# Function tables loaded by early first uses, and a new order at the start of an attention layer

## The edit

ScalarE evaluates a function from a table that has to be loaded when another set of functions was in use before. The change adds a helper `table(f)`, a one-column activation on a tile of its own, in three places of each image: Sqrt at the start of `layer1` ahead of its waits, Exp behind the third tile of the last chunk but one, and Sqrt behind the last exponential. TensorE now projects the first tile of the first chunk before it sums that chunk's squares, and the second tile before the second chunk's. VectorE writes the fill of the running maximum (`kmx`) behind the first normalisation.

```diff
+    warm = sb("warm", [P, 1], f32)
...
-              "x1_half", "r_tanh"]
+              "x1_half", "r_tanh", "tables"]
...
+            normalized(0)
             od.at(i * OD_STEPS)
             od.inc(nc.vector.memset(kmx, -3.0e38))
             od.wait()
-            normalized(0)
             for n in range(2):
                 summed(n)
...
+        def table(f):
+            nc.scalar.activation(warm[:, :], small[:, 2:3], f).then_inc(s("tables"), 1)
+
         def layer1(i):
 
+            act.wait_ge(s("tables"), 3 * i + 1)
+            table(ACT.Sqrt)
             for t in range(2):
                 act.wait_ge(s(f"xt_out{t}"), (min(i + 2, ni) if isinstance(i, int) else i + 1) * (16 * NC) + OPEN)
             act.wait_ge(s("gn_var1"), i + 1)
...
                     if t == 1 and n + 1 < NC:
                         root(n + 1)
+                    if t == 2 and n + 1 == NC - 1:
+                        act.wait_ge(s("tables"), 3 * i + 2)
+                        table(ACT.Exp)
...
                 nc.scalar.activation(ek[u], ekx[u], ACT.Exp).then_inc(s(f"ek_ready{u}"), 1)
+                if n == NC - 1:
+                    act.wait_ge(s("tables"), 3 * i + 3)
+                    table(ACT.Sqrt)
...
-            sums(0)
             for n in range(NC):
                 pe.wait_ge(s("an_ready"), i * NC + n + 1)
...
                     ins.then_inc(s("qkv_tile"), 1)
-                    if t == 0 and n + 1 < NC:
+                    if t == 0 and n == 0:
+                        sums(0)
+                    if t == (1 if n == 0 else 0) and n + 1 < NC:
                         sums(n + 1)
```

## What the kernel has to compute

```python
# layer 0
x = x + conv(_gn(x), w_off, b_off, w_conv)      # bilinear samples at learned offsets, times sigmoid(mask)
# layer 1, on _gn(x)
n = jnp.maximum(jnp.linalg.norm(x, axis=1, keepdims=True), EPS)
xn = x / n * g1 * c ** 0.5
qkv = jnp.einsum('oc,bchw->bohw', w_qkv, xn)
q = softmax(q, axis=-2) * scale                 # over the 32 dimensions of a head
k = softmax(k, axis=-1)                         # over the pixels and 4 memory keys
context = jnp.einsum('bhdn,bhen->bhde', k, v)
out = jnp.einsum('bhde,bhdn->bhen', context, q)
o = jnp.einsum('oc,bchw->bohw', w_out, out) + b_out[None, :, None, None]
x = x + _rms_norm(o, g2)
```

## Where the time went without the edit

| | |
|---|---|
| time, median of 3 runs | 4103.31 us (4101.28 to 4112.4) |
| profiled execution, its own time | 4107.46 us |
| its span | 4105.7 us |
| TensorE (PE) busy | 3722.1 us, 91% |
| VectorE (DVE) busy | 2998.4 us, 73% |
| ScalarE (ACT) busy | 2412.3 us, 59% |
| the chain of work that ended last | PE 70%, DVE 19%, ACT 6%, issue 4% |
| L1663, projections to q, k, v (PE) | 371.2 us, 9% of the chain |
| L1651, sums of squares (PE) | 2% of the chain |

### Profiler output for the unedited kernel

The page is one execution under the profiler, slowest core; times in us unless marked ns, Lnnn a source line. Parts: engine busy times, 40 slices in busy tenths (PEclk is TensorE's granted clock), DMA queues, the critical chain, the costliest instruction groups (busy, mean ns, idle before and its releaser), DMA issues.

```text
span 4105.7 us, 86323 instructions
## 1 busy us (share of the span) xinstructions
PE 3722.1 (91%) x34785; PEld 3073.6 (75%) x34785; DVE 2998.4 (73%) x6101; ACT 2412.3 (59%) x5061; POOL 11.9 (0%) x21
## 2 busy tenths in 40 slices
PE   4899979998899988999979999799997999889996
PEld 2688858887588876888758886688866888679974
DVE  7877758777587766877677776787757777576756
ACT  4665556665566546665565665666646656465545
POOL 1000000000000000000000000000000000000000
PEclk9999989999899999999999999999999999899998
DMA  3333205332053320533115331243302433023311
GB/s 131 123 111 103 77 1 167 113 110 75 6 173 109 111 67 24 176 112 106 48 44 168 108 106 39 83 138 116 101 27 99 140 107 98 20 91 94 95 37 42
DMA packets 314305, 379.37 MB, mean 92 GB/s; under 512 B 20142, under 2 KB 251054, under 8 KB 313614
## 3 DMA queue, kind: packets, MB, share of 16 engines
q1 hardware_dynamic: 313898, 373.76, 28.3%
HBM read 304.81 MB, written 68.88 MB: 91 GB/s over the span
## 4 chain that ended last, share of the span: by engine, by line
PE 70%; DVE 19%; ACT 6%; issue 4%; DMA 0%; DVEq 0%; SPq 0%; POOL 0%; ACTq 0%; POOLq 0%
PE bank L1513 30%; PE bank L1560 15%; PE bank L1663 9%; PE bank L1426 5%; PE bank L1484 3%; DVE work L811 2%; PE bank L1492 2%; DVE work L788 2%; PE bank L1651 2%; ACT work L1199 1%; PE bank L1409 1%; DVE x L847 1%; DVE work L694 1%; DVE work L796 1%; ACT work L1159 1%
## 5 line engine op out<-in xcount | busy, mean ns | idle before, releaser
L1513 PE MATMUL bank<-work,wt 128*128 128x256 f16 x13824 | 1724.0, 272 | 2.3 <-DVE work L811 2.3
L1513 PEld LDWEIGHTS bank<-work,wt 128*128 128x128 f16 x13824 | 1327.6, 97 | 132.5 <-DVE work L811 4.5
L811 DVE TENSOR_TENSOR work<-bank,work 128x360 f16<-128x360 f32 (+1 forms) x1536 | 848.2, 552 | 302.8 <-ACT work L1180 295.8
L1180 ACT ACTIVATE work<-bank 128x360 f16<-128x360 f32 (+1 forms) x1536 | 747.2, 487 | 462.0 <-PE bank L1560 438.4
L1560 PE MATMUL bank<-work 128*128 128x180 f16 (+1 forms) x9216 | 1005.0, 246 | 1.8 <-issue 0.8
L1560 PEld LDWEIGHTS bank<-work 128*128 128x128 f16 x9216 | 774.3, 97 | 64.6 <-issue 33.8
L1166 ACT ACTIVATE work<-work 128x512 f16<-128x512 f32 (+1 forms) x640 | 375.4, 587 | 397.6 <-DVE work L788 396.8
L788 DVE SCALAR_TENSOR_TENSOR work<-work,bank 128x512 f32<-128x512 f32 (+1 forms) x640 | 401.5, 627 | 239.6 <-ACT work L1159 229.6
L1159 ACT ACTIVATE work<-bank,small 128x512 f32<-128x512 f32 (+1 forms) x640 | 411.1, 642 | 277.5 <-PE bank L1484 273.5
L796 DVE SCALAR_TENSOR_TENSOR work<-work 128x512 f16<-128x512 f32 (+1 forms) x640 | 405.5, 634 | 50.6 <-ACT work L1166 45.2
L1663 PE MATMUL bank<-wqkvt,work 128*128 128x384 f32 x1024 | 371.2, 518 | 0.0
(11 more groups left out here) (160 smaller groups left out, 3423.7 us busy)
## 6 DMA issues: line engine op xcount, KB each, us to landing
work<-xt_scratch SPq DMA_DIRECT2D x1536, 128.0 KB
x<-in_x_dram SPq DMA_DIRECT2D x64, 512.0 KB, 5.4
xt_scratch<-work SPq DMA_DIRECT2D x128, 256.0 KB, 4.0
out_dram<-x SPq DMA_DIRECT2D x64, 512.0 KB, 3.0
work<-in_x_dram SPq DMA_DIRECT2D x56, 512.0 KB, 4.7
work<-in_x_dram SPq DMA_DIRECT2D x42, 640.0 KB, 4.4
work<-in_x_dram SPq DMA_DIRECT2D x14, 576.0 KB, 4.8
work<-in_L_conv_w_conv_dram SPq DMA_DIRECT2D x1, 2304.0 KB, 13.9
```

Source lines behind the costliest of these rows:

```text
L811: nc.vector.tensor_tensor(lo, src, hi, ALU.subtract).then_inc(s("s_lo"), 1)
L1180: nc.scalar.activation(hi, src, ACT.Copy).then_inc(s("s_hi"), 1)
L1513: ins = mm(bank[BANK_O[oh]][:, 0:MP].rearrange("p (u n) -> p u n", u=MB), wt[:, k * NH + half, a, oh * P:(oh + 1) * P], S[par][b][:, half, ...
```

## Measured

Run time went down by 0.89%.

The changed kernel takes 4066.71 us in the median of 4 runs (4064.89 to 4069.33), beside 4102.3 us of the kernel before on the same chip: a ratio of 0.9911 with a 95% interval of 0.989 to 0.9932. The profiled execution took 4069.33 us, its span is 4067.5 us, 38.2 us shorter than before.

The account below looks back on a forecast made before the run. No engine is full at the ends of each image's attention layer; a chain of waits through VectorE, ScalarE and TensorE bounds it. Gains of 19 + 9 + 3 = 31 us give 4072 us; predicted 4073 us, 4062 to 4086 in 8 of 10.

Parts of the forecast that it names:

- The two loads on the path: Table loads ahead of the group normalisation's root (seven images, probably none in the last) and output's first root (eight): 1.28 us each, 19 us.
- Exp counted as nothing: Load of Exp in the attention layer: worth nothing, since the chain there runs over VectorE's reduction to the sums of q.
- The order and the fill: Layer's start: TensorE no longer waits for fill (0.49 us) and added squares (0.61 us); 1.1 us in eight images, 9 us.
- The term that was mis-sized: the clock: Layer's start: denser early work may end TensorE's lower clock sooner, 0 to 0.8 us an image; 0.4 taken, 3 us.
- the sum of 31 us: All gains at both ends of the attention layers together: 19 us of loads, 9 of order and fill, 3 of clock.
- the 28 us of waits: The sum's part without the clock: 19 us of table loads and 9 us of fill and added squares.
- The way to the other side: Late root holds ScalarE, copies and banks; TensorE stalls, stays at 1.2 GHz: 44 us lost against 31, 4116 us; slower 0.02.

## Afterwards

### Why the prediction was right

**The main cause.** The kernel became 35.6 us faster (4102.3 to 4066.71 us) because waits were taken off the chain at the two ends of each image's attention layer, and because TensorE spent less of the layer's start at 1.2 GHz; by the traces each is about half of the gain. Counted where they stood, three waits gave 30.1 us over eight images: 9.7 us from the table of the group normalisation's root, 10.2 us from starting the projections ahead of the sums and the fill, and 8 loads of 1.28 us, 10.2 us, ahead of the output's first root. But the first two, 19.9 us, let TensorE begin earlier at 1.2 GHz, and what is begun earlier at half the clock is worth half as long as the clock rises no sooner. With the new order and the fill alone, TensorE began 10.3 us earlier, spent as long at 1.2 GHz as before, and 4.9 us were left at the last copy of a projection. Counted so, waits gave some 20 us (10 and 10.2), and the clock some 21.5 of the 42.0 us by which the first roots of the output came earlier.

The times agree in size. With the three first uses taken out again and the order kept, the kernel took 4088.16 us; with the first uses alone and the old order it took 4077.94 us. The gains of 14.6 and 24.9 us, against 4102.79 us beside them, add up to 39.5 us, near the 35.6 us of the whole; executions with the first uses alone differ by 20 us, so the sum can't settle the shares.

**The two loads on the path.** The prediction counted 7 + 8 loads of 1.28 us, 19 us. The traces have 9.7 us at the group normalisation's root, of which a late first root in one image of the kernel before made about 0.5 us, and 10.2 us at the output. The output's came off in full, the root's by about half, since TensorE's next work ran at 1.2 GHz; what came beyond that at the layer's start is the clock's. In the last image, where no tanh comes before, there was indeed no load: only 23 loads belong to the 24 first uses. All 23 are still there in the changed kernel, at the same 1283 ns: a load costs what stands behind it, and on an engine that had been idle for 16.61 us ahead of it nothing has to. The Trainium skill, page "ScalarE: Activation LUTs", section "What ACT_TABLE_LOAD costs", puts a switch at about 2.66 us, a load of about 1283 ns and a drain of about 1380 ns. The load's figure agrees with this case's trace; a drain doesn't show here, where the load of the output's root began 0.02 us behind the instruction before it and the root followed at once, and the root of the group normalisation ended 1.28 us earlier in most images, not 2.66 us.

**Exp counted as nothing.** The prediction took the load of Exp to be off the chain. This held. VectorE sets the pace from the last copy to the sums of q, and between the last copy and the last exponential of k all eight images gained 0.3 us. With Exp loaded at its first use again the kernel took 4069.63 us, beside 4066.71 us of the whole change, and the intervals of the two ratios to the kernel before overlap widely (0.9896 to 0.9931, and 0.989 to 0.9932).

**The order and the fill.** The prediction took 0.49 us of fill and 0.61 us of added squares in each image, 9 us. Over the eight images TensorE began 10.2 us earlier for it, since the small gaps around both went too; by the half above that is some 5 us of the end. With the fill alone put back the projections began 0.66 us later in most images, and the kernel took 4070.52 us.

**The term that was mis-sized: the clock.** The prediction took 0.4 us an image, 3 us, from the lower clock ending sooner, and gave denser early work as the reason. The size was too small, and the reason by itself doesn't hold. It went by a granted clock of 0.94 over 45 us, a stretch that begins 5.7 us behind TensorE's first work of the layer. The 8 us ahead of it were granted the lower level throughout, so there was more to gain (kernel before, same view by stretch):

```profile
522.00:530.00 8.00, 5.72 (x19) 4.51 (x20) 4.71 (x10) 5.20 (x9) 0.00 (x0) 0.50 0.00 0
```

In the changed kernel's trace 8.8 us came between the start of the sums or projections and the last copy, where no wait was removed: over the first 25 us of the eight layers, counted from the last statistics of layer 0's result, TensorE was granted 1.2 GHz for 118 us of 200 before and for 78 us after. Half of the earlier start and half of the time saved at 1.2 GHz make 30 us for the change, beside 28.7 us measured at the last copy; 5.2 us for the order and the fill alone, beside 4.9; and 18 us for the early tables alone, beside 19.0. So the clock's share up to the last copy is nearer 19 us than 8.8. About 2.8 us more came at the output (13.0 us less the 10.2 us of the loads), as in the first image, where the same four matmuls took 1.15 instead of 1.97 us at a granted clock of 1.00 instead of 0.54. Together this is some 21.5 us, or 11.6 us if the whole earlier start is put down to the waits, and not 3. It isn't due to the order alone: with projections first and no early tables those 118 us were still 118 us. With early tables and the old order it was 90 us, though in the fastest of five executions.

That the sum of 31 us came near the 35.6 us is partly luck: the 28 us of waits were worth some 20 us, since the two at the layer's start were counted in full, and the clock made up for it.

**What stays open.** What ends the stretch at the lower clock isn't settled. Within one execution of the kernel before, five images of the same code were granted 0.66 over their first 25 us, two 0.80 and one 0.73; and executions of the kernel with the early tables alone lay between 4070.54 us at a mean clock of 0.971 and 4091.18 us at 0.963. Neither how long TensorE stood idle nor when it began decides it: in the first image it had waited 4.67 us with the new order alone and 4.64 us with the tables alone, beginning 7.16 and 7.34 us behind the last statistics, and the granted clock over the 25 us was 0.66 and 0.80. That the change as a whole raises the clock is plain from whole executions, 0.971 or 0.972 in its four beside 0.963 to 0.966 in nine of the kernel before; how it does is not shown.

**The way to the other side.** The prediction's way to a slower kernel was that the root, coming later, holds ScalarE and through it banks and TensorE. The root did wait 2.59 us for the sums in the first image instead of 1.29 us, but copies still waited for projections and not the other way about: over the whole changed kernel the copies of the q tiles waited 122.0 us for TensorE, while the 27.1 us that the projections' matmuls stood idle for a release are put down to the normalised pixels, none to a copy.

### What to carry to other kernels

Look for a table load right behind a long wait of its engine: a dummy first use of the function ahead of the wait moves the load into that idle time, as long as nothing in between needs another table. Price it by the chain and not by the count of loads: of 23 loads moved here the 8 ahead of the output's root were worth 1.28 us each, the 7 ahead of a start of TensorE at 1.2 GHz about half of that unless the clock also rises sooner, and the 8 that ran beside VectorE's work nothing that shows. Where one engine's first work waits for two results, put first what waits for the earlier one, and read the granted clock of the stretch behind it before the earlier start is counted in full.

### What the runs showed of the hardware

An earlier start of TensorE isn't an earlier rise of its clock. With projections first and no early tables, TensorE began 10.3 us earlier over eight images, the time at 1.2 GHz over the first 25 us of each layer was 118 us as before, and only 4.9 us were left at the last copy, about half, as at half the clock. The clock also differed between executions of one kernel by more than many a change is worth: with the tables alone, 4070.54 us at a mean granted clock of 0.971 and 4091.18 us at 0.963. The Trainium skill, page "TensorE: Matmul & The Clock Gate", section "What's actually happening", calls the count of matmuls at the lower clock "run-variable". The 58, 71 and 77 matmuls that three images of one trace got done in the same 19.5 us of busy time fit that, within a single run.
